# Attention scores in tiles of 64 queries and 336 keys, and no identity copy in a batch's first chunk

## The chip, the cores and the metric

One core of a Trainium2 chip runs the whole program. The metric is the time of one execution on the device, in microseconds (us); smaller is better. The engines are TensorE (PE, with its weight loads listed apart as PEld), VectorE (DVE), ScalarE (ACT), GpSimd (POOL) and SyncE (SP), which issues the DMAs.

## The reference, cut to what matters

The input is x with 8 batches of 2048 rows of 512 numbers, all in float32. A block of a transformer is computed:

```
h = layernorm(x) * (1 + ca) + sa
q, k, v = split(h @ w_qkv.T)                      # 16 heads of 32 columns
for each chunk of 256 queries:                    # 8 chunks in a batch
    keys = the 16 first of the batch, and those of the own chunk and the chunk before
    scores = q @ keys.T / sqrt(32), -1e9 where a key is later than the query,
             256 or more back, or in the first 16 and counted already
    o = softmax(scores) @ values
x = x + ga * (o @ w_out.T)
h = layernorm(x) * (1 + cb) + sb
x = x + gb * ffn(h)                               # 512 -> 64, 16 relus for each, -> 512
```

In the first chunk of a batch there is no chunk before, so the keys that lie up to 255 back are missing.

## The kernel before, in words

The program goes through 64 chunks of 256 queries, one step for each. A step has 32 slots, one for each head and tile of 128 queries. Every engine has its own list of instructions in program order, written out by hand: tables (`DENSE`, `RELU_AT`, `ACC_AT`, `DVE_SLOTS`, `POOL_SLOTS`) say in which slot each piece of work stands. No scheduler moves anything later; engines wait for each other by semaphores alone, and each engine takes its list strictly in order.

A **score group** `u` is 4 heads by 128 queries. TensorE writes it into the four banks of `s_bank`, one bank for each head (`scores`, L1021). The columns are 128 keys that can be too far back, then 16 prefix keys and two blocks of 128 keys, 400 in all (`WIN`). There are 8 groups for each chunk; the first two of a chunk are issued in the step before. The head is 32 deep, so a matmul uses 32 rows of the array, and the 4 heads of a group stand in 4 row strips. The queries of one matmul are its weights: 32 queries are 32 columns of the array, so that 16 matmuls cover 4 heads by 4 pieces of 32 queries. Each piece has its own window of keys, shifted by 32: 304 columns where all keys exist, fewer in a batch's first chunk (`low` cuts the window at the left). A float32 matmul appears in the trace as two weight loads and two matmul records, so a group has 32 records.

Then DVE works on the group. `wrap` (L814) overwrites the last block's columns where the key is later than the query, by a predicated copy of 512 columns (L819): with the scores of the far block, whose valid columns are just those that are masked here, or, in a batch's first chunk (`place` 0), with the identity matrix, which only fills the place: there the masks `mask_tile0` and `mask_tile1` put -1e30 on those columns anyway. `rowmax` (L837) adds the mask, writes the negated scores to `probs` and the maximum to `negm`, once per head. ACT takes the exponentials (L624), TensorE transposes them (L1090) into `pt_bank`, ACT copies that out (L692) and POOL splits the result (L531, L533). The 16 prefix columns of 8 heads go together: POOL packs them (`ppack`, L522), TensorE transposes them (L1097), ACT copies them to `tails` (L650). The values are multiplied at L1115 and L1118. `pt_bank` is one bank that these transposes take in turns.

Around it the step interleaves the projections (L1001, L1005, L1009), the two layer norms (statistics on DVE at L743, a reciprocal square root by 12 small instructions on POOL at L496 to L502) and the small network: 16 relus on ACT (L682), each taken up by DVE in `acc` (L871). POOL adds a bias to 1024 columns in one instruction (L548).

Of the kernel before, what the change touches and what calls it, by code (L numbers as in the profile page):

```python
# [12 lines left out]
P = 128  # L13
NEG = -1e30
EPS = 1e-5
HEADS, WINDOW, PREFIX = 16, 256, 16
RSQRT_MAGIC = 0x5F3759DF
FAR, MID, DIAG = 0, 1, 2
WIN = 3 * P + PREFIX
# [86 lines left out]
def attention_block(nc, x, x_t, w_qkv_t, w_out_t, win, bin_, w1, b1, w2, b2, wout, bout, c_t, wmod, out):  # L106
# [6 lines left out]
    DH = D // HEADS  # L113
    M = win.shape[1]
# [6 lines left out]
    with ExitStack() as ctx:  # L121
        def sb(name, shape, dt=F32):
            return ctx.enter_context(nc.sbuf_tensor(name, shape, dt))

        def sem(name):
            return ctx.enter_context(nc.semaphore(name))
# [14 lines left out]
        gab = sb("gab", [P, 2, 2, D])  # L141

        ident = sb("ident", [P, P])

        beyond = sb("beyond", [P, P], I8)
# [26 lines left out]
        qt = sb("qt", [P, 2, G, CH])  # L175
# [26 lines left out]
        s_bank = ctx.enter_context(nc.psum_tensor("s_bank", [P, 4, 512], F32))  # L202
# [18 lines left out]
        pt_ready, pt_free, pts_ready, wrapped = sem("pt_ready"), sem("pt_free"), sem("pts_ready"), sem("wrapped")  # L221
# [58 lines left out]
        def low(place, tile):  # L280

            return (2 - tile) * P if place == 0 else 0
# [8 lines left out]
        def wait_apart(eng, *waits):  # L291
            for s_, v in waits:
                eng.wait_ge(s_, v)
# [436 lines left out]
        def _(dve):  # L730
# [53 lines left out]
            for i in range(2):  # L784
                dve.wait_ge(setup_pe, 3 + i)
                g, a, b = (gate_rows[i], *(relu[0:NB, 4 * j:4 * j + 4, :].rearrange("p a b -> p (a b)") for j in range(2)))
# [27 lines left out]
            def wrap(s, u):  # L814

                place = s.place(u // GROUPS)
                wait_apart(dve, (s_ready, s.n(GROUPS, u + 1)))
                far = s_bank[:, :, 0:P] if place else ident[:, :].unsqueeze(1).to_broadcast([P, 4, P])
                dve.copy_predicated(s_bank[:, :, 2 * P + PREFIX:WIN], beyond[:, :].unsqueeze(1).to_broadcast([P, 4, P]),  # L819
                                    far).then_inc(wrapped, 1)  # L820

            def rowmax(s, i):
                ahead, i_ = divmod(i, SLOTS)
                tile, h = divmod(i_, 16)
                place = s.place(ahead)
                lo = kept(place, tile)
                m = {(0, 0): mask_tile0, (0, 1): mask_tile1, (1, 0): mask_tile2}.get((place, tile), mask_none)
                waits = []
                if i % 4 == 0:
                    wrap(s, i // 4)  # L830
                    waits.append((wrapped, s.n(GROUPS, i // 4 + 1)))
                if i % 8 == 0 and i > 0:

                    waits.append((pt_ready, s.turn("P", i // 8 - 1) + 1))
                if waits:
                    wait_apart(dve, *waits)
                dve.tensor_tensor_reduce(out=probs[:, h, lo:KEPT], in0=s_bank[:, h % 4, P + lo:WIN], in1=m[:, :],  # L837
                                         scale=-1.0, scalar=3e38, op0=ALU.add, op1=ALU.min,
                                         accum_out=negm[:, tile, h:h + 1]).then_inc(m_ready, 1)
# [126 lines left out]
        def _(pe):  # L966
# [23 lines left out]
            def transpose_xn(bk, half):  # L990
                for i in range(2):
                    for t in range(2):
                        kd = 2 * half + i
                        ins = pe.transpose(bk[:, i * CH + t * P:i * CH + (t + 1) * P],
                                           xn[:, t, kd * P:(kd + 1) * P], ident[:, :])
                return ins

            def project_qk(bk, par, q, atom):
                gi, k = divmod(atom, KD)
                col = (q // 2) * D + (2 * (q % 2) + gi) * P  # L1000
                return pe.matmul(bk[:, gi * CH:(gi + 1) * CH], wqkv[:, k, col:col + P], ht[:, par, k, :],  # L1001
                                 start=k == 0, stop=k == KD - 1)

            def project_v(bk, par, t, k):
                return pe.matmul(bk[:, :], ht[:, par, k, t * P:(t + 1) * P], wqkv[:, k, 2 * D:3 * D],  # L1005
                                 start=k == 0, stop=k == KD - 1)

            def out_project(bk, t, g):
                return pe.matmul(bk[:, :], ot[:, t, g, :], wo[:, g, :], start=g == 0, stop=g == G - 1)  # L1009

            def ffn_up(bk, k):
                for t in range(2):
                    rows = slice(t * M, (t + 1) * M)
                    ins = pe.matmul(bk[rows, 0:P], win2[:, k, rows], h2t[:, k, t * P:(t + 1) * P],
                                    start=k == 0, stop=k == KD - 1, skip_group_check=True)
                return ins

            def ffn_down(bk, t):
                return pe.matmul(bk[:, :], acc[:, :], wout2[:, t, :], start=True, stop=True)

            def scores(s, u):  # L1021

                ahead, u_ = divmod(u, GROUPS)
                tile, g = divmod(u_, G)
                par = s.k if ahead == 0 else 1 - s.k
                lo, at = low(s.place(ahead), tile), tile * P
                for r in range(4):

                    start_, end = max(lo, r * DH), WIN - P + (r + 1) * DH
                    q0 = tile * P + r * DH  # L1030
                    for j in range(4):
                        rows = slice(j * DH, (j + 1) * DH)
                        ins = pe.matmul(s_bank[r * DH:(r + 1) * DH, j, start_:end], qt[rows, par, g, q0:q0 + DH],  # L1033
                                        kw[par][rows, g, at + start_:at + end], start=True, stop=True)
                ins.then_inc(s_ready, 1)

# [5 lines left out]
            for q in range(4):  # L1042
# [4 lines left out]
                for atom in range(2 * KD):  # L1047
                    ins = project_qk(d_bank[q % 2], 0, q, atom)
                ins.then_inc(dense_ready[q % 2], 1)
            pe.wait_ge(dense_free[0], 3)  # L1050
            for k in range(KD):
                ins = project_v(d_bank[0], 0, 0, k)
# [6 lines left out]
            pe.wait_ge(w_loaded, 16 * W_LOADS)  # L1059
            pe.wait_ge(setup_dve, SETUP_DVE)  # L1060
            scores(Step(0, 0, True, False, 0), 0)
            pe.wait_ge(m_ready, 4)
            scores(Step(0, 0, True, False, 0), 1)
            pe.wait_ge(const_done, ZEROED)

            pe.matmul(pv_bank[:, :], vp[:, 0, :], wqkv[:, 0, 0:D], start=True, stop=True)

            def next_scores(s, u):
                waits = [(m_ready, s.n(SLOTS, 4 * u))]
                if u == 2:  # L1070

                    waits.append(s.taken("QK3", 1))
                if u == GROUPS:
                    waits += [s.taken("QK2"), (keys_moved, s.n(16, 16))]
                    if s.place() == 0:
                        waits.append((prefix_moved, s.b * 16 + 16))
                wait_apart(pe, *waits)
                scores(s, u)
# [94 lines left out]
            for name in EPI:  # L1173
# [14 lines left out]
                for atom in range(ATOMS[name.rstrip("_")]):  # L1188
                    if name in ("OP0", "OP1"):
                        ins = out_project(bank_, int(name[2]), atom)  # L1190
                    elif name in ("T2a", "T2b"):
                        ins = transpose_xn(bank_, "ab".index(name[2]))
                    elif name[:2] == "UP":
                        ins = ffn_up(bank_, atom)
                    else:
                        ins = ffn_down(bank_, int(name[2]))
# [32 lines left out]
```

## Time and profile before

| what | value |
|---|---|
| median of 3 runs | 3556.15 us (3555.96 to 3559.46) |
| the profiled execution's own time | 3558.82 us |
| span of its trace, first to last instruction | 3557.1 us |
| granted TensorE clock, mean | 0.995 of full speed |
| busy: PE, DVE, ACT, POOL | 99%, 72%, 70%, 50% |
| DMA, mean | 69 GB/s |

The span is first to last instruction; the profiled execution took 1.7 us more than its span and lies 2.7 us above the median of the three runs. Busy times are unions of the instructions of one engine. The end of a matmul is modelled in this profile and overlaps the next one, so the distance between two starts says more about TensorE than a duration does. An idle time is put down to what ended it.

### The profile page before, as it was taken

To read this page: it belongs to the slowest core of one execution; us is meant where nothing else is said; L and a number is where in the kernel's file an instruction comes from. 1 tells how busy PE (TensorE), PEld (TensorE's weight loads), DVE (VectorE), ACT (ScalarE), POOL (GpSimd) and SP (SyncE) were. 2 spreads that over 40 slices of the span, in tenths; PEclk is the share of its full clock that TensorE was granted. 3 is DMA by queue.
4 is the path that set the end of the run, shared out by engine and by line. 5 is a ranking of instruction groups with operands and counts; after the bars stand their busy time and mean duration, and the time that the engine had idled before them with its cause. 6 is when DMAs were issued, how large, how long until landed. Compare 5 with 4: busy or idle time off the path is not lost. (4 is left out here: it accounts for less than half of the span.)

```text
span 3557.1 us, 117351 instructions
## 1 busy us (share of the span) xinstructions
PE 3511.9 (99%) x44587; PEld 2247.6 (63%) x44587; DVE 2547.1 (72%) x8305; ACT 2501.5 (70%) x7374; POOL 1769.3 (50%) x4243
## 2 busy tenths in 40 slices
PE   8999999999999999999999999999999999999997
PEld 6666666666666666666666666666666666666664
DVE  4776777776777767767777767767767767677675
ACT  2777777777777777777777777777777777777765
POOL 3554554544544544544544545545545545545444
PEclk9999999999999999999999999999999999999998
DMA  4212122222222122122122221222221221221221
GB/s 177 67 59 75 59 73 75 59 66 73 61 72 73 53 69 83 52 71 65 59 81 66 59 75 61 70 75 60 64 80 61 65 75 54 77 74 55 69 69 40
DMA packets 222383, 246.12 MB, mean 69 GB/s; under 512 B 51056, under 2 KB 149360, under 8 KB 221824
## 3 DMA queue, kind: packets, MB, share of 16 engines
q1 hardware_dynamic: 221824, 238.63, 21.5%
q8 instruction: 356, 5.83, 0.7%
q14 instruction: 203, 1.66, 0.2%
HBM read 168.60 MB, written 35.82 MB: 57 GB/s over the span
## 5 line engine op out<-in xcount | busy, mean ns | idle before, releaser
L692 ACT ACTIVATE pts<-pt_bank 128x512 f32<-128x512 f32 (+1 forms) x1024 | 593.1, 579 | 820.5 <-PE pt_bank L1090 820.1
L624 ACT ACTIVATE probs<-probs,negm 128x272 f32<-128x272 f32 (+1 forms) x2052 | 1036.9, 507 | 52.2 <-DVE negm L837 52.2
L1001 PE MATMUL d_bank<-ht,wqkv 128*128 128x256 f32 x4160 | 1062.0, 383 | 1.3 <-issue 1.3
L531 POOL TENSOR_SCALAR_AFFINE_SELECT pts<-pts 128x256 f32<-128x256 f32 x896 | 371.3, 414 | 1148.2 <-ACT pts L692 1146.1
L1001 PEld LDWEIGHTS d_bank<-ht,wqkv 128*128 128x128 f32 x4160 | 733.6, 191 | 183.6 <-issue 120.2
L819 DVE COPY_PREDICATED s_bank<-beyond,s_bank 128x512 f32<-128x512 int8 x448 | 310.5, 693 | 480.1 <-PE s_bank L1033 480.1
L1090 PEld LDWEIGHTS pt_bank<-ident,probs 128*128 128x128 f32 x3968 | 470.9, 141 | 281.3 <-issue 184.9
L837 DVE CUSTOM_DVE_ANT_0 probs<-s_bank,mask_none 128x272 f32<-128x272 f32 x1664 | 633.9, 437 | 14.3
L1090 PE MATMUL pt_bank<-ident,probs 128*128 128x128 f32 x3968 | 618.7, 277 | 8.4 <-ACT tails L650 8.4
L871 DVE SCALAR_TENSOR_TENSOR acc<-relu,small,acc 128x128 f32<-128x128 f32 x990 | 485.2, 490 | 90.6 <-ACT relu L682 32.1
L533 POOL TENSOR_SCALAR_AFFINE_SELECT pts<-pts 128x256 f32<-128x256 f32 x1024 | 461.9, 452 | 141.1 <-ACT pts L692 141.1
L1005 PE MATMUL d_bank<-wqkv,ht 128*128 128x512 f32 x1032 | 519.6, 606 | 0.8 <-DVE tmp L862 0.3
L1009 PE MATMUL d_bank<-wo,ot 128*128 128x512 f32 x1040 | 509.9, 593 | 0.0
L682 ACT ACTIVATE relu<-st,small 128x128 f32<-128x128 f32 x1024 | 470.1, 484 | 0.0
L557 POOL TENSOR_TENSOR x<-tmp,x 128x512 f32<-128x512 f32 x262 | 365.8, 1397 | 196.3 <-DVE tmp L862 196.3
L1115 PE MATMUL pv_bank<-pts,vring 128*32 128x128 f32 x11568 | 423.7, 275 | 0.8 <-issue 0.8
L1033 PE MATMUL s_bank<-kw,qt 32*32 32x304 f32 (+1 forms) x16448 | 398.3, 411 | 1.9 <-DVE negm L837 1.9
L624 ACT ACTIVATION_READ_ACCUMULATOR probs<-probs,negm 128x1 f32 x2052 | 396.3, 193 | 0.0
L1115 PEld LDWEIGHTS pv_bank<-pts,vring 128*32 128x32 f32 x11568 | 313.0, 110 | 122.2 <-issue 118.3
L1033 PEld LDWEIGHTS s_bank<-kw,qt 32*32 32x32 f32 x16448 | 119.4, 103 | 243.6 <-issue 241.4
L862 DVE TENSOR_TENSOR tmp<-d_bank,gab 128x512 f32<-128x512 f32 x262 | 179.6, 686 | 127.4 <-PE d_bank L1009 122.7
L1005 PEld LDWEIGHTS d_bank<-wqkv,ht 128*128 128x128 f32 x1032 | 169.2, 193 | 126.4 <-issue 121.4
(104 smaller groups left out, 3653.2 us busy)
## 6 DMA issues: line engine op xcount, KB each, us to landing
xin<-in_x SPq DMA_DIRECT2D x66, 512.0 KB, 5.0
x<-in_x SPq DMA_DIRECT2D x66, 512.0 KB, 3.7
out<-x SPq DMA_DIRECT2D x66, 512.0 KB, 2.9
xt<-in_x_t SPq DMA_DIRECT2D x64, 512.0 KB, 3.6
kw<-kw SPq DMA_DIRECT2D x64, 512.0 KB, 3.7
rts<-scr_r SPq DMA_DIRECT2D x1024, 32.0 KB, 1.8
scr_r<-rinvt SPq DMA_DIRECT2D x1024, 1.0 KB
spread<-scr_s SPq DMA_DIRECT2D x64, 256.0 KB, 3.2
```

The lines of the kernel that those rows point to most:

```text
L533: pool.affine_select(out=pair[:, :, DIAG, :], in_=pair[:, :, DIAG, :], compare_op=ALU.is_ge, fill=0.0, base=0, pattern=[[0, 2], [1, P]], c ...
L624: act.activation(probs[:, h, lo:KEPT], probs[:, h, lo:KEPT], ACT.Exp, scale=-1.0, bias=negm[:, tile, h:h + 1], accum_out=sums[:, tile, h:h ...
L682: act.activation(relu[:, j % 8, :], st[:, :], ACT.Relu, bias=b1c[:, j:j + 1], scale=w1c[:, j:j + 1]).then_inc(relu_ready, 1)
L692: act.activation(pts[:, h:h + 2, lo:3, :], pt_bank[:, :].rearrange("p (a b n) -> p a b n", a=2, b=2)[:, :, lo - 1:2, :], ACT.Copy).then_in ...
L837: dve.tensor_tensor_reduce(out=probs[:, h, lo:KEPT], in0=s_bank[:, h % 4, P + lo:WIN], in1=m[:, :], scale=-1.0, scalar=3e38, op0=ALU.add, ...
L871: ins = dve.scalar_tensor_tensor(out=acc[:, :], in0=relu[:, j % 8, :], scalar=w2c[:, j:j + 1], in1=acc[:, :], op0=ALU.mult, op1=ALU.add)
L1001: return pe.matmul(bk[:, gi * CH:(gi + 1) * CH], wqkv[:, k, col:col + P], ht[:, par, k, :], start=k == 0, stop=k == KD - 1)
L1005: return pe.matmul(bk[:, :], ht[:, par, k, t * P:(t + 1) * P], wqkv[:, k, 2 * D:3 * D], start=k == 0, stop=k == KD - 1)
L1009: return pe.matmul(bk[:, :], ot[:, t, g, :], wo[:, g, :], start=g == 0, stop=g == G - 1)
L1033: ins = pe.matmul(s_bank[r * DH:(r + 1) * DH, j, start_:end], qt[rows, par, g, q0:q0 + DH], kw[par][rows, g, at + start_:at + end], start= ...
L1090: ins = pe.transpose(pt_bank[:, to:to + P], probs[:, h + a, at:at + P], ident[:, :])
L1115: pe.matmul(pv_bank[j * DH:(j + 1) * DH, cols], vring[:, (slot0 + block_) % 4, h * DH:(h + 1) * DH], pts[:, h, block_, :], start=g == 2 * ...
```

## The change

Two edits. In `scores` a matmul now takes 64 queries (`M` is 64) instead of 32, so a group has 8 matmuls instead of 16, on tiles of 32 rows by 64 columns of the array. The window of 64 queries is 32 keys wider: 336 columns instead of 304. In `wrap` the predicated copy stays where there is a far block; in a batch's first chunk it is replaced by a memset of one column of a tile that nobody reads, which raises the semaphore `wrapped` for the instruction behind it.

```
--- before
+++ after
@@ attention_block
         ident = sb("ident", [P, P])
+        nothing = sb("nothing", [P, 1])
...
@@ wrap
                 place = s.place(u // GROUPS)
                 wait_apart(dve, (s_ready, s.n(GROUPS, u + 1)))
-                far = s_bank[:, :, 0:P] if place else ident[:, :].unsqueeze(1).to_broadcast([P, 4, P])
-                dve.copy_predicated(s_bank[:, :, 2 * P + PREFIX:WIN], beyond[:, :].unsqueeze(1).to_broadcast([P, 4, P]),
-                                    far).then_inc(wrapped, 1)
+                if place:
+                    dve.copy_predicated(s_bank[:, :, 2 * P + PREFIX:WIN], beyond[:, :].unsqueeze(1).to_broadcast([P, 4, P]),
+                                        s_bank[:, :, 0:P]).then_inc(wrapped, 1)
+                else:
+                    dve.memset(nothing[:, :], 0.0).then_inc(wrapped, 1)
...
@@ scores
-                for r in range(4):
-                    start_, end = max(lo, r * DH), WIN - P + (r + 1) * DH
-                    q0 = tile * P + r * DH
+                for r in range(2):
+                    start_, end = max(lo, r * M), WIN - P + (r + 1) * M
+                    q0 = tile * P + r * M
                     for j in range(4):
                         rows = slice(j * DH, (j + 1) * DH)
-                        ins = pe.matmul(s_bank[r * DH:(r + 1) * DH, j, start_:end], qt[rows, par, g, q0:q0 + DH],
+                        ins = pe.matmul(s_bank[r * M:(r + 1) * M, j, start_:end], qt[rows, par, g, q0:q0 + M],
                                         kw[par][rows, g, at + start_:at + end], start=True, stop=True)
                 ins.then_inc(s_ready, 1)
```

No instruction changes its place among the others. On TensorE, in a step where all keys exist, this stands around a score group before (`ht,wqkv` is a projection, `pts,vring` and `tails,vp` are the values):

```order
L1001 MATMUL d_bank<-ht,wqkv 128x256 x2
L1033 MATMUL s_bank<-kw,qt 32x304 x16
L1115 MATMUL pv_bank<-pts,vring 32x128 x8
L1118 MATMUL pv_bank<-tails,vp 32x128 x4
L1115 MATMUL pv_bank<-pts,vring 32x128 x8
```

And now, at the same place (line numbers are four higher):

```order
L1005 MATMUL d_bank<-ht,wqkv 128x256 x2
L1037 MATMUL s_bank<-kw,qt 64x336 x8
L1119 MATMUL pv_bank<-pts,vring 32x128 x8
L1122 MATMUL pv_bank<-tails,vp 32x128 x4
L1119 MATMUL pv_bank<-pts,vring 32x128 x8
```

Sixteen matmuls of 304 columns have become eight of 336; what comes before and behind is the same. In a batch's first chunk, with fewer keys, a group of the second query tile before, and what surrounds it (`ident,probs` are the transposes):

```order
L1009 MATMUL d_bank<-wo,ot 128x512
L1033 MATMUL s_bank<-kw,qt 32x176 x4
L1033 MATMUL s_bank<-kw,qt 32x208 x4
L1033 MATMUL s_bank<-kw,qt 32x240 x4
L1033 MATMUL s_bank<-kw,qt 32x272 x4
L1005 MATMUL d_bank<-wqkv,ht 128x512
```

And now:

```order
L1013 MATMUL d_bank<-wo,ot 128x512
L1037 MATMUL s_bank<-kw,qt 64x208 x4
L1037 MATMUL s_bank<-kw,qt 64x272 x4
L1009 MATMUL d_bank<-wqkv,ht 128x512
```

The widest window of such a group stays 272 columns; the narrower ones of each pair take its width. On DVE, in a batch's first chunk, between the first and the second score group of the second query tile (`scale2t` is a small transpose for the layer norm, `acc` the small network, `tmp` a gated sum), this stood before:

```order
L905 STREAM_TRANSPOSE scale2t<-scale 128x32
L871 SCALAR_TENSOR_TENSOR acc<-relu,small,acc 128x128 x3
L848 RECIPROCAL rinv<-sums 128x8
L850 STREAM_TRANSPOSE rinvt<-rinv 128x32
L871 SCALAR_TENSOR_TENSOR acc<-relu,small,acc 128x128 x2
L862 TENSOR_TENSOR tmp<-d_bank,gab 128x512
L819 COPY_PREDICATED s_bank<-beyond,ident 128x4x128
L837 ISA probs,negm<-s_bank,mask_tile 128x272
```

And now:

```order
L909 STREAM_TRANSPOSE scale2t<-scale 128x32
L875 SCALAR_TENSOR_TENSOR acc<-relu,small,acc 128x128 x3
L852 RECIPROCAL rinv<-sums 128x8
L854 STREAM_TRANSPOSE rinvt<-rinv 128x32
L875 SCALAR_TENSOR_TENSOR acc<-relu,small,acc 128x128 x2
L866 TENSOR_TENSOR tmp<-d_bank,gab 128x512
L824 MEMSET nothing 128x1
L841 ISA probs,negm<-s_bank,mask_tile 128x272
```

The predicated copy with the identity is a memset of one column; the list around it is the same, and on ACT, POOL and SP the lists are the same.

## Rows read from the trace of the kernel before

**Rows 1.** The page: the span, and busy time by engine.

```profile
span 3557.1 us, 117351 instructions
...
PE 3511.9 (99%) x44587; PEld 2247.6 (63%) x44587; DVE 2547.1 (72%) x8305; ACT 2501.5 (70%) x7374; POOL 1769.3 (50%) x4243
```

**Rows 2.** Waits of PE: what waited, for whom; total us, times, longest.

```profile
PE pt_bank L1090 <- ACT tails L650: 8.4, 8, 1.2
...
PE s_bank L1033 <- DVE negm L837: 1.9, 1, 1.9
```

**Rows 3.** Groups by shape on PE: count of records, busy us, mean ns.

```profile
L1033 PE MATMUL s_bank<-kw,qt 32*32 32x304 f32 x14336 | 356.7, 427 | 0.0
...
L1033 PE MATMUL s_bank<-kw,qt 32*32 32x48 f32 x272 | 9.8, 213 | 1.9 <-DVE negm L837 1.9
```

**Rows 4.** Timeline of PE, full group: start us, us, what, records.

```profile
999.79 0.59 PE L1009 MATMUL d_bank<-wo,ot 128*128 128x512 f32 x1
1000.31 0.79 PE L1033 MATMUL s_bank<-kw,qt 32*32 32x304 f32 x32
1001.04 0.88 PE L1115 MATMUL pv_bank<-pts,vring 128*32 128x128 f32 x24
```

**Rows 5.** Stretches of that group, L1033 alone: length; PE, PEld busy (records under way).

```profile
1000.30:1000.42 0.12, 0.11 (x16) 0.11 (x28) 1.00 0.00 0
1000.42:1000.59 0.17, 0.17 (x16) 0.12 (x30) 1.00 0.00 0
1000.59:1000.71 0.12, 0.12 (x32) 0.00 (x0) 1.00 0.00 0
```

**Rows 6.** Timeline of PE in a batch's first chunk: three groups.

```profile
505.36 0.53 PE L1033 MATMUL s_bank<-kw,qt 32*32 32x48 f32 x32
505.82 0.86 PE L1115 MATMUL pv_bank<-pts,vring 128*32 128x128 f32 x24
...
530.35 0.74 PE L1033 MATMUL s_bank<-kw,qt 32*32 32x176 f32 x32
531.02 0.43 PE L1115 MATMUL pv_bank<-pts,vring 128*32 128x128 f32 x8
...
536.08 0.74 PE L1033 MATMUL s_bank<-kw,qt 32*32 32x176 f32 x32
536.89 1.13 PE L1005 MATMUL d_bank<-wqkv,ht 128*128 128x512 f32 x2
```

**Rows 7.** Weight loads by shape: count, busy us, mean ns.

```profile
L1033 PEld LDWEIGHTS s_bank<-kw,qt 32*32 32x32 f32 x16448 | 119.4, 103 | 243.6 <-issue 241.4 <-DVE negm L837 2.2
...
L1014 PEld LDWEIGHTS d_bank<-h2t,win 128*64 128x64 f32 x1056 | 57.0, 138 | 50.3 <-issue 50.3
```

**Rows 8.** Groups by shape on DVE: the copies that go, and a one-column memset.

```profile
L819 DVE COPY_PREDICATED s_bank<-beyond,ident 128x512 f32<-128x512 int8 x66 | 51.6, 781 | 68.9 <-PE s_bank L1033 68.9
...
L810 DVE MEMSET sums<- 128x1 f32 x6 | 0.1, 59 | 0.1
```

**Rows 9.** Timeline of the second batch's first chunk, PE, ACT, DVE and POOL.

```profile
518.18 0.70 DVE L819 COPY_PREDICATED s_bank<-beyond,ident 128x512 f32<-128x512 int8 x1 [1.04 <-PE s_bank L1033]
518.37 0.56 POOL L498 TENSOR_TENSOR rs<-rs,half_var 128x2 f32<-128x2 f32 x1
...
520.92 2.36 POOL L548 TENSOR_TENSOR x<-x,gbb 128x1024 f32<-128x1024 f32 x1
...
521.14 3.20 DVE L871 SCALAR_TENSOR_TENSOR acc<-relu,small,acc 128x128 f32<-128x128 f32 x3
...
525.90 0.69 DVE L819 COPY_PREDICATED s_bank<-beyond,ident 128x512 f32<-128x512 int8 x1
...
527.12 0.52 ACT L624 ACTIVATE probs<-probs,negm 128x272 f32<-128x272 f32 x1 [2.02 <-DVE negm L837]
...
528.53 0.26 ACT L650 ACTIVATE tails<-pt_bank 128x128 f32<-128x128 f32 x1
...
528.92 0.63 PE L1090 MATMUL pt_bank<-ident,probs 128*128 128x128 f32 x4 [1.24 <-ACT tails L650]
```

## The prediction

> **What bounds the kernel now.** I read the page first. TensorE is busy for 3511.9 of 3557.1 us, the other engines for 72% at most [rows 1]. A busy TensorE need not be at its peak, so I looked next at what it waits for. Only two of its waits concern this change: 8 waits that end with the copy of `tails` on ACT, 8.4 us in all, one in each batch, and one of 1.9 us for `negm` at the opening [rows 2]. Everywhere else TensorE sets the pace: what makes its stream longer or shorter moves the end one for one, and what DVE saves counts only in those places.
>
> **How long a score group takes on TensorE.** Durations overlap, so I take starts. A full group begins at 1000.31 and the next work at 1001.04: 0.73 us [rows 4]. In a batch's first chunk a group whose last window has 272 columns takes 0.67 (530.35 to 531.02), and one whose last window has 144 takes 0.46 (505.36 to 505.82) [rows 6]. The mean record grows from 213 ns at 48 columns to 427 at 304 [rows 3], which is 214/256 = 0.836 ns for each column. The stretches show two passes: 16 records are under way by 1000.42, no more of them by 1000.59, and all 32 by 1000.71 [rows 5]. Two passes over the last window take 2 x 0.836 ns x columns: 0.508, 0.455 and 0.241 us for 304, 272 and 144. What is left is 0.22 in all three, so it doesn't depend on the width. It has three parts. The 16 tiles of a pass all start between 1000.31 and 1000.42 [rows 4, 5]: I take 15 steps in 0.10 us, 6.7 ns each (7.3 at most). The weights are loaded ahead of the first pass. And the array empties: the 512 columns of the work before take 0.428 of the 0.52 us from 999.79 to 1000.31, which leaves 0.09 [rows 4].
>
> **The change on TensorE, part by part.**
> - 32 columns more in two passes: 2 x 32 x 0.836 = +53 ns.
> - Weights of 64 columns. A load of 32 rows by 64 columns isn't in the trace. The nearest rows are 103 ns for 32 by 32 and 138 for 128 by 64 [rows 7]. The difference is 35 at most, part of which may belong to the rows; 32 columns at 0.836 ns are 27. I take +27; the bounds are 0 (the load hides) and +35.
> - Eight tiles fewer start: 8 x 6.7 = -54 ns. The bounds are -58 (at 7.3) and -27: in the trace the fifth tile, the second of its row strip, starts 4 x 6.7 = 27 ns after the first, just as long as a load of 32 columns lasts. If the second tile of a strip has to wait for the first one's load, it starts 54 ns in and half of this saving is lost.
> - Emptying the array: no change; I take 0.
>
> Together 53 + 27 - 54 = +26 ns. There are 14336/32 = 448 full groups [rows 3]: 448 x 0.026 = **+11.6 us**. The other 16448/32 - 448 = 66 groups [rows 7] keep their widest window: 27 - 54 = -27 ns each, **-1.8 us**.
>
> The Trainium skill ("TensorE: Matmul & The Clock Gate", part 3, on packing small matmuls) gives the span of packed tiles as one matmul and some 4 ns for each further tile. The trace has about 6.7 in its place. By the rule eight tiles fewer save 32 ns instead of 54, and an estimate from it is 514 x 0.022 = 11 us above the sum below; the measured spacing is used.
>
> **The change on DVE.** The 66 copies with the identity last 0.70 where nothing disturbs them [rows 8, 9]; a one-column memset lasts 0.06 [rows 8]: 0.64 us less each, 42 us of DVE time. DVE is no bound, so nearly all of it is worth nothing. Three places are left.
> - The wait of each first chunk. I follow it back in the second batch [rows 9]. TensorE starts the transposes at 528.92, when ACT has copied `tails` (528.53). ACT got there after two exponentials, of which the first waited for DVE until 527.12. DVE gave `negm` after the identity copy of 525.90. That copy stood behind a chain without gaps that begins with three `acc` at 521.14, which took 3.20 us. They lay beside POOL's bias instruction of 520.92, which lasted until 523.28, so that 2.1 of the 3.20 fall into it. POOL had begun it when its chain of small instructions was through. And one instruction of that chain, of 518.37, lasted 0.56 where its like take 0.20, beside the identity copy of 518.18. So both copies are on this path: the second with 0.64, the first with 0.37 through POOL, 1.0 us together. TensorE's wait is 1.24 by its modelled idle time. 8 x 1.01 = **-8.1 us**, if all eight are alike. If the first copy's share doesn't arrive, it is 8 x 0.64 = -5.1; if the waits vanish whole, -8.4 and some 0.2 for each that the modelled ends of the matmuls ahead cover, near -10.
> - The group of 536.08 is followed 0.81 later, not 0.67, by a projection [rows 6] that waits for a free bank, behind DVE. One more identity copy stands shortly before it: 8 x 0.14 = **-1.1 us**, or 0.
> - The opening: TensorE waits 1.9 us for the first `negm` [rows 2], which stands behind an identity copy: **-0.6 us**.
>
> On the port there is a rule of the Trainium skill ("SBUF — State Buffer", who interferes with whom): a DVE instruction with two inputs in SBUF shuts out a POOL instruction that reads SBUF, and the other way round, for its whole length. The rows of 518.18 and 518.37 agree; by the rule the memset, which reads nothing, can't block POOL, and the 0.37 comes back in full; without the rule the bound of -5.1 above would be as likely.
>
> Nothing is queued anew: the memset waits for the same semaphore as the copy did, and `rowmax` behind it too. In the other 56 chunks DVE gets a group 26 ns later, but TensorE is then 26 ns later as well, so no wait appears.
>
> **The sum.** 11.6 - 1.8 - 8.1 - 1.1 - 0.6 = 0.0 us. The profiled execution's 3558.82 stays 3559. It lies 2.7 us above the median of 3556.15, so the median to expect is 3556; I say 3557, as the bounds of the waits reach further up than down. A loss and several gains of ten microseconds in all cancel. What a measurement of this kernel can tell from no change is 0.2%, 7.1 us.
>
> **Rivals.**
> - The second tile of a row strip waits for the first one's load (slower). The place is the start of all 514 groups; the price is 27 ns each, 13.9 us, and the time 3571. It decides from the first full group on. For it: the 27 ns above fit a load exactly. Against it: 28 of a group's 32 loads are under way or done by 1000.42, first and second ones of the same strip together [rows 5]. 0.12.
> - The start shrinks by less, because only 0.6 of the 0.10 us goes with the number of tiles and the rest with the group (slower): 514 x 0.4 x 54 ns = 11.1 us, 3568. For it: the rows can't tell spacing from a fixed delay. Against it: the 0.22 that is left is the same in three kinds of group. 0.06. (This is where the skill's 4 ns for each tile would lead.)
> - The wait in the first chunks stays, as something else on ACT or POOL is as late (slower). Then 9.2 us of gains are missing: 3566. For it: POOL's bias instruction blocks `acc` for up to 2.36 us whenever it starts, and may fall otherwise. Against it: the chain from the second copy to `tails` has no other work in it that waits. 0.08.
> - The wider weights cost nothing, as their load hides beside the first pass (faster): 514 x 27 ns = -13.9 us, 3543. For it: the remainder of 0.22 can't be split exactly from rows of 10 ns. Against it: 138 against 103 ns [rows 7]. 0.12.
> - The fixed 0.22 goes by the number of records, and half of it disappears (faster): 0.11 less and 0.05 for the wider window, 0.06 less in 448 groups, 27 us; 7 more in the others, and the 9.8 of waits: 3512. Against it: the 0.09 for emptying the array also stands behind a single wide matmul [rows 4]. 0.04.
>
> **How the numbers follow.** The forecast has 0.58. Its own bounds are -5.1 or -10 for the waits, 0 or -1.1 for the projection, and +3 ns or -3 ns in each group (1.4 us): 3553 to 3563. Nearly all of it lies within 0.2%; I give 0.02 of it to each side. Faster is 0.12 + 0.04 + 0.02 = 0.18, within 0.2% 0.54, slower 0.12 + 0.06 + 0.08 + 0.02 = 0.28. The range takes in the forecast and the slower cases, 3550 to 3571; it leaves out the faster ones, 0.16.
>
> **What would show it.** In the profile after, a full group should take 0.75 to 0.76 from its start to the next, with a mean record of 427 + 27 + 13 = 467 ns at 336 columns (the longer load counts in one pass of two), and a weight load near 130; a group of a first chunk 0.64 and 0.43. At 0.78 the first or second rival holds, at 0.73 the one of the hidden load, under 0.70 the last. The 8 waits of TensorE for `tails` should fall from 8.4 us to under 2.5, POOL's small instruction beside the former copy from 0.56 to 0.20, the opening's wait from 1.9 to 1.3. The prediction is wrong if the time per step of a full chunk grows by more than 0.3 us or doesn't grow at all.

## The result and the profile after

The changed kernel takes 3550.75 us (median of 20 runs, 3548.33 to 3554.41), the kernel before 3556.44 in the same rounds (20 runs, 3555.0 to 3560.16). The ratio is 0.9983, with a 95% interval of 0.9977 to 0.9989: 5.7 us faster. The forecast was no change, 3557, in a range from 3550 to 3571. The time lies at the low edge of the range, and the interval of the ratio excludes 1, so the change is real.

The page, the waits of TensorE and its groups by shape, of the kernel after; they answer to [rows 1 to 3, 7]. The line numbers are 4 higher from `scores` on.

```profile
span 3548.2 us, 100903 instructions
...
PE 3510.6 (99%) x36363; PEld 2241.7 (63%) x36363; DVE 2499.8 (70%) x8305; ACT 2498.6 (70%) x7374; POOL 1753.0 (49%) x4243
```

```profile
PE pt_bank L1094 <- ACT tails L651: 1.6, 2, 1.0
...
PE s_bank L1037 <- DVE negm L841: 1.6, 1, 1.6
```

```profile
L1037 PE MATMUL s_bank<-kw,qt 32*64 32x336 f32 x7168 | 367.8, 466 | 0.0
...
L1037 PE MATMUL s_bank<-kw,qt 32*64 32x80 f32 x272 | 12.5, 253 | 1.6 <-DVE negm L841 1.6
...
L1037 PEld LDWEIGHTS s_bank<-kw,qt 32*64 32x64 f32 x8224 | 119.6, 129 | 243.3 <-issue 241.4 <-DVE negm L841 1.9
```

The timeline of TensorE after: the same full group as in [rows 4], and groups of the second batch's first chunk, as in [rows 6].

```profile
993.26 0.59 PE L1013 MATMUL d_bank<-wo,ot 128*128 128x512 f32 x1
993.79 0.82 PE L1037 MATMUL s_bank<-kw,qt 32*64 32x336 f32 x16
994.54 0.86 PE L1119 MATMUL pv_bank<-pts,vring 128*32 128x128 f32 x24
```

```profile
500.76 0.50 PE L1037 MATMUL s_bank<-kw,qt 32*64 32x80 f32 x16
501.19 0.86 PE L1119 MATMUL pv_bank<-pts,vring 128*32 128x128 f32 x24
...
530.68 0.71 PE L1037 MATMUL s_bank<-kw,qt 32*64 32x208 f32 x16
531.32 1.12 PE L1009 MATMUL d_bank<-wqkv,ht 128*128 128x512 f32 x2
```

A full group takes 0.75 us from its start to the next work, 0.02 to 0.03 more than before; the exact starts give 751 and 726 ns, +25. The small groups take 0.43, and the one ahead of a projection that waited 0.64 instead of 0.81. The wait for `tails` fell from 8.4 to 1.6 us. So far all is as forecast but the opening's wait, which was to fall to 1.3 and is 1.6. What is not is the step. The next rows are the first hidden-layer matmul of the program and of two full steps that follow each other, before and then after.

```profile
72.17 1.09 PE L1014 MATMUL d_bank<-h2t,win 128*64 128x128 f32 x16
...
1037.88 1.09 PE L1014 MATMUL d_bank<-h2t,win 128*64 128x128 f32 x16
...
1092.21 1.09 PE L1014 MATMUL d_bank<-h2t,win 128*64 128x128 f32 x16
```

```profile
68.12 1.09 PE L1018 MATMUL d_bank<-h2t,win 128*64 128x128 f32 x16
...
1031.43 1.09 PE L1018 MATMUL d_bank<-h2t,win 128*64 128x128 f32 x16
...
1085.86 1.09 PE L1018 MATMUL d_bank<-h2t,win 128*64 128x128 f32 x16
```

A full step takes 54.33 us before and 54.43 after: 0.10 more, with eight groups that each take 0.025 more. Half of what the groups lost came back within the step. The first row of each shows something else: the setup ended 4.05 us earlier in the profiled execution after. Over the ten traces of this study that row lies anywhere between 67.7 and 72.2, whatever was edited, so spans are compared from this row on: 3484.9 us before and 3480.1 after.

To find where the half went, the records of TensorE in both traces were put side by side (their order is the same), and the distances from start to start compared:

| term | forecast, us | measured, us |
|---|---|---|
| 448 full groups, +26 ns forecast, 24.5 measured | +11.6 | +11.0 |
| 66 groups of first chunks, -27 ns | -1.8 | -1.8 |
| wait for `tails` in first chunks | -8.1 | -7.1 |
| wait of the projection in first chunks | -1.1 | -1.3 |
| opening, wait for `negm` | -0.6 | -0.3 |
| **values behind a full group: 224 x -16.8 ns** | 0 | **-3.75** |
| **prefix transpose behind a projection: 64 x -24 ns** | 0 | **-1.56** |
| sum | 0.0 | -4.8 |

The interval of the ratio reaches from 3.9 to 8.2 us less, so the 0.9 between 4.8 and 5.7 is within it. The prediction had nothing for the two bold terms. Without them the measured terms come to +0.5; that this is so near the forecast is in part luck, as misses of 0.2 to 1.0 us in both directions cancel.

**The values.** They use tiles of 128 rows by 32 columns, four at a time. The groups by shape, before and then after, show the busy time of the values falling by 7.5 us on each line with the same records (the two lines take turns and overlap; from start to start 3.75 us are left):

```profile
L1115 PE MATMUL pv_bank<-pts,vring 128*32 128x128 f32 x11568 | 423.7, 275 | 0.8 <-issue 0.8
...
L1118 PE MATMUL pv_bank<-tails,vp 128*32 128x128 f32 x4112 | 214.0, 273 | 0.0
```

```profile
L1119 PE MATMUL pv_bank<-pts,vring 128*32 128x128 f32 x11568 | 416.2, 275 | 0.9 <-issue 0.9
...
L1122 PE MATMUL pv_bank<-tails,vp 128*32 128x128 f32 x4112 | 206.5, 273 | 0.0
```

Two stretches of 21 ns each from the values' first start on, values alone, before (the columns are the stretch, its length, TensorE's busy time in it with the count of records under way, the granted clock, and two of the DMAs):

```profile
1001.04:1001.06 0.02, 0.02 (x2) 1.00 0.00 0
1001.06:1001.08 0.02, 0.02 (x4) 1.00 0.00 0
```

and the first of them after:

```profile
994.54:994.56 0.02, 0.02 (x4) 1.00 0.00 0
```

Before, two of the four tiles are under way in the first 21 ns, after it all four. The exact starts of the four are 0, 7, 24 and 40 ns in this group before and 0, 7, 14 and 20 after. A late fourth start ends late: from the first start of the values to the transposes behind them it takes 17 ns longer before than after (medians of 224 places, 1902 and 1885). Behind the groups of a first chunk, also of 32 records but with four different widths, the fourth starts at 20 even before.

**The prefix transpose.** One place in the middle of a step, TensorE and ScalarE, before and then after:

```profile
1008.67 1.02 PE L1005 MATMUL d_bank<-wqkv,ht 128*128 128x512 f32 x2
1008.94 0.58 ACT L692 ACTIVATE pts<-pt_bank 128x512 f32<-128x512 f32 x1
...
1009.66 0.30 PE L1097 MATMUL pt_bank<-ident,ppack 128*128 128x128 f32 x1
```

```profile
1002.17 1.02 PE L1009 MATMUL d_bank<-wqkv,ht 128*128 128x512 f32 x2
1002.41 0.58 ACT L693 ACTIVATE pts<-pt_bank 128x512 f32<-128x512 f32 x1
...
1003.14 0.30 PE L1101 MATMUL pt_bank<-ident,ppack 128*128 128x128 f32 x1
```

The two projections and the transpose lie 0.99 us apart before, 0.97 after. Matmuls of 512 columns follow each other after 0.43, so 0.86 would do. The transpose needs `pt_bank` back, and ScalarE's copy out of it ends at 1009.52, 0.14 ahead of the transpose (1002.99 and 0.15 after). This is a wait that no list of waits names: the modelled end of the second projection (1008.67 + 1.02 = 1009.69) covers it. ScalarE doesn't follow TensorE here, it comes straight from its own work, so 25 ns more ahead of this place shorten the wait by as much. At all four places of a step the transpose starts 0.144 us (median) behind the end of such a copy, but the other three keep their distances within 2 ns: there the copy comes as much later as TensorE does.

### The profile page after: what moved, and what is told of

Its sections match the earlier page's. It is cut to its first block and busy times, and to the rows that moved or that the text cites. A ratio compares the mean times of both kernels' runs of the same rounds, so it can differ in the third digit from the quotient of the medians.

```text
span 3548.2 us, 100903 instructions
## 1 busy us (share of the span) xinstructions
PE 3510.6 (99%) x36363; PEld 2241.7 (63%) x36363; DVE 2499.8 (70%) x8305; ACT 2498.6 (70%) x7374; POOL 1753.0 (49%) x4243
## 5 line engine op out<-in xcount | busy, mean ns | idle before, releaser
L1119 PE MATMUL pv_bank<-pts,vring 128*32 128x128 f32 x11568 | 416.2, 275 | 0.9 <-issue 0.9
L1037 PE MATMUL s_bank<-kw,qt 32*64 32x336 f32 (+1 forms) x8224 | 407.7, 449 | 1.6 <-DVE negm L841 1.6
L1119 PEld LDWEIGHTS pv_bank<-pts,vring 128*32 128x32 f32 x11568 | 305.5, 110 | 127.0 <-issue 127.0
L1037 PEld LDWEIGHTS s_bank<-kw,qt 32*64 32x64 f32 x8224 | 119.6, 129 | 243.3 <-issue 241.4
```

What stands on the lines that cost most here:

```text
L1037: ins = pe.matmul(s_bank[r * M:(r + 1) * M, j, start_:end], qt[rows, par, g, q0:q0 + M], kw[par][rows, g, at + start_:at + end], start=Tru ...
L1119: pe.matmul(pv_bank[j * DH:(j + 1) * DH, cols], vring[:, (slot0 + block_) % 4, h * DH:(h + 1) * DH], pts[:, h, block_, :], start=g == 2 * ...
```

## The experiments

**The two halves of the change apart.** First the scores alone, with the identity copy kept:

```
-                for r in range(4):
-                    start_, end = max(lo, r * DH), WIN - P + (r + 1) * DH
+                for r in range(2):
+                    start_, end = max(lo, r * M), WIN - P + (r + 1) * M
```

> The scores by 64 queries alone; the identity copy stays. Theory A (the group really is 25 ns longer, 0.751 for 0.726 us, but two things behind it take part of that back): groups 448 x 25 - 66 x 27 ns = +9.4 us; the first round of the values behind a full group starts its third and fourth tile 10 and 20 ns earlier, -3.75 us; the prefix transpose of slot 17, which waits for ACT's copy-out of the bank, takes up 25 ns in each step, -1.6 us. Together +4 us: 3560, ratio 1.0011. The wait for tails in each first chunk stays at 8 to 9 us. Rival B (nothing behind the group moves, as the prediction had it, and the copy's removal brings 15 us): +9.4 us, 3566, ratio 1.0026. Rival C (the 64-query tiles bring the gain): 3551 or less.

Measured: 3561.05 us, ratio 1.0012 (1.0003 to 1.0021) to 3557.12 of before in the same rounds. Slower by 3.9, not by the 9.8 that the forecast of the groups alone gives (9.2 with the measured lengths). Then the memset alone, scores by 32:

> The memset alone; scores by 32 queries. Theory A: the waits for tails fall from 8.4 to about 1.6 us (-7.1 from start to start), the projection's wait goes (-1.1), the opening gives -0.65: -8.9 us, 3547.5, ratio 0.9975, so faster than both kernels. The values' third and fourth tiles stay late (24 and 40 ns). Rival B: -15 us, 3541. Rival C: no change, 3556.

Measured: 3546.03 us, 0.9968 (0.9956 to 0.9979), 11.1 less; from the first hidden-layer matmul to the end the traces differ by 8.7. So the whole gain of the change comes from the memset, and the wider scores cost some 4 to 5 us of it. Put together the two halves give -7.2, the change -5.7, within what the intervals allow.

**Is it the number of matmuls, or their width?** The changed kernel with each window cut in two halves of 168 columns: tiles as after, 32 records as before.

```
+                        mid = (start_ + end) // 2
+                        for a, b in ((start_, mid), (mid, end)):
+                            ins = pe.matmul(s_bank[r * M:(r + 1) * M, j, a:b], qt[rows, par, g, q0:q0 + M],
+                                            kw[par][rows, g, at + a:at + b], start=True, stop=True)
```

> As the changed kernel, but each window of 64 queries is written by two matmuls of half its columns, so a group has 16 matmuls on 8 tiles of 32 by 64. It asks what makes the values' third and fourth tile late behind a full group of the old kernel. Theory D (the number of matmuls that stand in the queue): they are late again, fourth tile at 36 to 42 ns behind full groups, and the time is about 3554.5 plus what the second halves' loads cost. Theory E (the tile's width of 32 columns, four column strips): fourth tile at 20 ns, about 3551.

Measured: 3578.14 us, 1.0055 (1.0043 to 1.0068). Theory E lies 27 us below that and theory D 24, less what it had left open for the second halves; neither had the group itself longer. Its timeline, the stretch of its start (scores alone), and the values' first 21 ns:

```profile
1003.02 0.87 PE L1039 MATMUL s_bank<-kw,qt 32*64 32x168 f32 x32
1003.83 0.64 PE L1121 MATMUL pv_bank<-pts,vring 128*32 128x128 f32 x15
```

```profile
1003.01:1003.13 0.12, 0.11 (x8) 0.11 (x13) 1.00 0.00 0
...
1003.83:1003.85 0.02, 0.02 (x3) 1.00 0.00 0
```

The group takes 0.80 (exactly 802 ns, +51 to the changed kernel); 514 x 51 ns are 26 of the 27 us. In the stretch in which before started 16 records [rows 5], 8 start here, 13.4 ns apart, and so they do in each of the group's four passes: a tile's second half takes a place in the row of starts although it uses the same tile. So the price of 6.7 ns goes by the matmul (two records each) and not by the tile. Eight matmuls more in a group are 8 x 6.7 = 54 ns; 51 were measured. Each of them also loads its tile's weights anew; whether the load or the matmul sets the 13.4 was not separated. The values' third tile starts at 13 and the fourth at 29 ns, between the 20 and the 38 to 40 of the two kernels, so that neither theory holds.

**Is it the order?** Scores by 32 with heads in the outer loop, so that the four heads of a piece of queries no longer end one after the other:

```
-                for r in range(4):
-                    for j in range(4):
+                for j in range(4):
+                    for r in range(4):
```

> As the memset alone (32 queries, 16 tiles), but the four pieces of 32 queries of one head follow each other, so the last tiles of all four column strips start within 20 ns, in place of 80. Theory D (number of matmuls): the values' fourth tile stays at 36 to 42 ns behind full groups, time 3547.5. Theory F (a column strip is free for the values only some time after its own last tile): the fourth tile comes at 20 ns and the time is 3.7 us lower, about 3544. If the four loads of one row strip follow each other (27 ns each), the group would be some 0.3 us longer: 3547 + 150.

Measured: 3547.85 us, 0.9970 (0.9959 to 0.9981), as without the reordering (3546.03). The values' four tiles start at 0, 7, 22 and 38 ns. The order plays no part.

**Do all 16 tiles have to run to the end?** Scores by 32, and the first 64 columns left out, so that two of the four pieces have shorter windows (their part of the result is missing):

```
-                    start_, end = max(lo, r * DH), WIN - P + (r + 1) * DH
+                    start_, end = max(lo, 2 * DH, r * DH), WIN - P + (r + 1) * DH
```

> Scores by 32 queries and no identity copy, but the first 64 columns of the scores are left out (their part of the result is missing): the first two of a group's four column strips shrink from 304 to 240 and 272 columns, the other two keep 304. The number of matmuls, their order and the last end of a group stay. Theory U: the values' third and fourth tiles start late (24 and 38 ns after the first instead of 13 and 20) only where all 16 tiles of the group are under way until its end; with two strips done earlier they start after 13 and 20, and the values lose 15 to 17 ns: 256 x 15 = 3.8 us less than with whole strips, 3542 us. Theory R: the lateness goes by the number of records alone (32 in place of 16); the fourth starts 38 ns late as before, 3546 us. The group itself takes 0.725 us under both.

Measured: one run, 3545.75 us, with a long setup: its first hidden-layer matmul starts at 71.94 us, that of the 32-query kernel with the memset at 69.39. From there to the end it takes 3472.1, the other 3476.1: 4.0 less. The values' stretch and their group:

```profile
997.54:997.56 0.02, 0.02 (x4) 1.00 0.00 0
```

```profile
L1119 PE MATMUL pv_bank<-pts,vring 128*32 128x128 f32 x11568 | 416.2, 275 | 0.9 <-issue 0.9
```

All four start within 20 ns, in each of the 256 places, with 32 records and 16 tiles as before; the busy time is that of the changed kernel, and the values take 3.9 us less than with whole windows. That is what the theory of the 16 tiles expected; the count of records alone falls. The group itself stayed at 0.72. The number of tiles is not all of it, as the 29 ns behind 8 tiles of two matmuls each show. What in the array or in its queue makes the third and fourth tile late was not found.

**Is the prefix transpose's distance a wait?** The transpose one projection matmul later, in the changed kernel and in the one with the memset alone:

```
-                    if i % 8 == 1:
-                        tail(s, i // 8)
...
-                    for name, atom in PE_SLOTS[i]:
+                    for n_, (name, atom) in enumerate(PE_SLOTS[i]):
                         dense(s, name, atom)
+                        if i % 8 == 1 and n_ == 0:
+                            tail(s, i // 8)
```

> The changed kernel with the transpose of the packed prefix (`tail`, four in each step) put one projection matmul later. In the changed kernel this transpose starts 0.561, 0.289, 0.532 and 0.509 us (medians of the four places) after the start of the matmul ahead of it, where matmuls of the same shapes follow each other after 0.428, 0.215, 0.428 and 0.428. Theory W: the 0.133, 0.074, 0.104 and 0.081 are a wait for ScalarE's copy out of the shared transpose bank, which the busy row of TensorE covers. One matmul later nothing is left of it: 64 x 0.39 = 25 us less, 3526 us, and this is also why a score group that takes 25 ns longer ahead of one of the four places cost nothing there. Theory X: the distance is a fixed price of the change from a projection to a transpose; nothing is gained, 3551 us. Theory Y: the copy of `tails` then comes later too and the values wait for it, so that half or more of the gain comes back as a wait for `tails` (1.6 us in the changed kernel, over 10 us here): 3535 to 3545 us.

> Scores by 32 queries as before the change, no identity copy, and the packed prefix's transpose one projection matmul later. Theory W (a wait is taken out): 3546 - 26 = 3520 us, and about 5 us faster than the same with 64-query scores: with the hidden wait gone in both, the 25 ns of each group that it had absorbed (1.56 us in all) now count as well, so the distance between the two score forms grows from 4.7 to 6 us. Theory X (a fixed price): 3546 us. Theory Y: 3530 to 3540 us, with waits for `tails`.

Measured: 3530.37 us for the first, 0.9921 (0.9906 to 0.9935), and 3525.68 for the second, 0.9910 (0.9893 to 0.9926), beside 3558.87 of before. The first one's timeline and group by shape, and then that group of before:

```profile
1000.49 1.02 PE L1009 MATMUL d_bank<-wqkv,ht 128*128 128x512 f32 x2
1001.34 0.27 PE L1101 MATMUL pt_bank<-ident,ppack 128*128 128x128 f32 x1
```

```profile
L1101 PE MATMUL pt_bank<-ident,ppack 128*128 128x128 f32 x257 | 70.1, 273 | 0.0
```

```profile
L1097 PE MATMUL pt_bank<-ident,ppack 128*128 128x128 f32 x257 | 77.3, 301 | 0.4
```

Two projections and the transpose now lie 0.85 us apart instead of 0.97 or 0.99; at all four places the distance is the 0.43 or 0.215 that the shape ahead needs. A full step takes 54.06 us in the first:

```profile
1028.61 1.09 PE L1018 MATMUL d_bank<-h2t,win 128*64 128x128 f32 x16
...
1082.67 1.09 PE L1018 MATMUL d_bank<-h2t,win 128*64 128x128 f32 x16
```

That is 0.37 less than in the changed kernel, 64 x 0.37 = 23.7 us; the ratios to before differ by 0.62%, 22 us, of 25 expected. In the kernel with the memset alone it gave 20 of 26 expected. It was a wait, and moving the transpose takes most of it; the wait for `tails` grew only from 1.6 to 4.3 us. Of the absorption: between these two kernels the prefix transpose takes back 0 ns of a group's 25, where it took back 24 before the move. Their distance, 5.3 us from the first hidden-layer matmul on, was to be 6; it had been 3.9 between the two without the move. Part of the rest is taken back at one other place in the step, where transposes stand behind a projection and are 34 ns (median) nearer to it.

**One wait more of that kind.** The second transposition of the normalised x (`T2b`) one projection later as well:

```
-         ("QK3", 4, 43), ("T2b", 1, 44), ("QK3", 2, 43)]
+         ("QK3", 5, 43), ("T2b", 1, 44), ("QK3", 1, 43)]
```

> As the 32-query kernel with the prefix's transpose moved, and in addition the second transposition of the normalised x (`T2b`) one projection matmul later. In every kernel so far it starts 0.375 us after the projection ahead of it, which takes 0.215. Theory W: the 0.16 is a wait for ScalarE's modulation of the first half; 64 x 0.16 = 10 us less than without this move, 3510 us. Rival: its own modulation then comes later, and the hidden layer's first matmuls wait for `h2t`: no gain, 3520 us, with TensorE's wait for `h2t` grown from 1.3 us.

Measured: 3545.34 us, 0.9962 (0.9947 to 0.9977), 20 slower than without this move. The waits of TensorE:

```profile
PE d_bank L1013 <- ACT h2t L603: 16.7, 63, 0.5
```

The rival's wait came, in 63 steps, and was larger than the one to be removed: 0.26 us in each, where the 32-query kernel with the prefix transpose moved has one single wait for `h2t` of 1.3 us. The move had also pushed `T2b` into the next slot, behind the score group that opens it, so that it came later by more than one matmul. The 0.16 itself was thus not tested.

The fastest version is the one with scores by 32, the memset and the later prefix transpose: 3525.68 us, 0.9910 of before. It beats the changed kernel by 0.7%.

## Why the prediction missed

**What failed** is the step that "what makes its stream longer or shorter moves the end one for one", with "no wait appears" and "no change; I take 0" for emptying the array as its details. The prediction was right that 448 groups take 25 ns longer, and wrong that 448 x 25 ns reach the end. Behind a group stood two things that the change also moved, and which the sum put at nothing: the start of the values' third and fourth tile, which came 10 and 19 ns earlier (medians) behind 8 tiles than behind 16, so that the work behind began 17 ns earlier, and a wait for ScalarE in the prefix transpose, which was there before and shrank by what the group grew. Together they took back 5.3 of 11.0 us. With them the sum is -4.8, beside -5.7 measured. No rival named either; the search for waits ended at the list of them, and the list is blind where a modelled end covers a wait. The Trainium skill ("Perfetto Trace Analysis", Tensor Engine Instruction) says that the profiler estimates the end of a matmul from its size and a delay of SBUF and doesn't observe it. The trace agrees: the projection shown above ends 0.03 us behind the start of the transpose that waited 0.13 for another engine. The prediction also held that a measurement of this kernel tells nothing below 0.2%; with 20 runs of each it told 0.17%.

**The group.** 53 of columns, 27 of load, -54 of starts: 26 forecast, 25 measured. The two passes show the terms apart (medians of 448 groups): from the first pass to the second 282 ns before and 333 after, which is 27 for the columns and 24 for the load; from the second to the next work 444 and 417, which is 27 for the columns and -54 for the starts. The mean record is 466 ns (467 forecast), the load 129 (near 130), the small group 0.43. The rival of the second tile's wait (0.78) and that of the hidden load (0.73) are out, and the one that the fixed 0.22 goes by records (under 0.70) too. The start's price is one for each matmul and not for each tile, as the kernel with the halves showed; in the change both fell alike. The Trainium skill gives some 4 ns for each further tile ("TensorE: Matmul & The Clock Gate", part 3). The trace disagrees: 6.7 ns between starts, and 51 ns for eight matmuls.

**The first chunks.** Forecast -8.1, measured -7.1. The second batch after, DVE, POOL, ACT and TensorE, answers to [rows 9]:

```profile
513.53 0.06 DVE L824 MEMSET nothing<- 128x1 f32 x1 [0.81 <-PE s_bank L1037]
...
513.95 0.20 POOL L499 TENSOR_TENSOR rs<-rs,half_var 128x2 f32<-128x2 f32 x1
...
516.14 2.36 POOL L549 TENSOR_TENSOR x<-x,gbb 128x1024 f32<-128x1024 f32 x1
...
517.49 2.07 DVE L875 SCALAR_TENSOR_TENSOR acc<-relu,small,acc 128x128 f32<-128x128 f32 x3
...
521.15 0.06 DVE L824 MEMSET nothing<- 128x1 f32 x1
...
521.75 0.52 ACT L625 ACTIVATE probs<-probs,negm 128x272 f32<-128x272 f32 x1 [1.36 <-DVE negm L841]
...
523.16 0.26 ACT L651 ACTIVATE tails<-pt_bank 128x128 f32<-128x128 f32 x1
...
523.56 0.63 PE L1094 MATMUL pt_bank<-ident,probs 128*128 128x128 f32 x4 [0.58 <-ACT tails L651]
```

The small POOL instruction lasts 0.20, as forecast, and none of the 12 in its chain lasts over 0.25 in any batch. In this batch the wait is still 0.58 of 1.24, and in the fifth 1.0; in the other six it is gone from the list. In these two DVE's statistics of the next rows of x began 0.6 and 0.9 us after the start of POOL's gate instruction (the one that writes `gbb`), in the others between 0.41 before and 0.03 after it; and POOL's bias instruction, counted from the same start, began 0.13 us earlier than before in the one and 0.41 later in the other, 0.36 to 0.79 earlier in the rest. So the rival of the wait that stays held in two batches of eight; why the statistics were late there was not tried. The projection's -1.3 is seven times the 0.14 of the forecast and once 0.35. At the opening the memset also gives 0.64, but the second `rowmax` behind it starts 0.52 us after the first instead of 0.23, so that 0.3 of the forecast 0.6 is left; why the first is slower there is open.

**The criterion.** The prediction called itself wrong if a full step grew by more than 0.3 us or not at all. It grew by 0.10, where the working gave 0.21: eight groups of 0.025, less four times 0.017 and once 0.03. The bound was too wide to see the miss.

## What to carry to other kernels

A busy TensorE row can hide waits of a tenth of a microsecond: hold the distance between two starts against that of the same shapes elsewhere, and where it is longer, look for a wait. Moving the waiting instruction one matmul later can remove it (here 0.37 us of each step), if what hangs on it has room; the second such move here cost 20 us. A wait of this kind swallows small losses ahead of it where the other engine doesn't follow TensorE, which here was so at one place of four. A change of tiling is also a change for the first tiles of what follows in another tiling. Where an edit has two halves, price and run them apart: here one half earned 11 us and the other gave 4 to 5 of it back.

## What the runs showed of the hardware that was not expected

- Where 16 tiles of 32 by 32 with equal windows run to a group's end, the third and fourth of the next four tiles of 128 by 32 start 22 to 24 and 38 to 40 ns after the first (medians); behind 8 tiles of 32 by 64, or where 8 of the 16 have windows 32 or 64 columns shorter, 13 and 20; behind 8 tiles of 32 by 64 with two matmuls each, 13 and 29. The order of the 16 hardly matters (22 and 38 instead of 24 and 40).
- Tiles start 6.7 ns apart with one matmul on each (16 in 100 ns, 8 in 47), and 13.4 apart with two in succession on each.
- The end of the setup, as the first hidden-layer matmul shows it, moved by up to 4.5 us between the ten profiled executions; the change itself accounts for 0.4 of it, in the opening's scores.
